# New orders around expert 2's first weights and in the tail of a state-space and mixture-of-experts layer

### What does this kernel compute?

```python
xn = layernorm(x)                                   # x: 4 x 256 x 256
# s = state-space block of xn
zxbcdt = xn @ W_in.T                                # z, xBC, dt
xBC = silu(depthwise_conv4(xBC) + b_conv)           # -> x, B, C
Y = ssd(x * softplus(dt + dt_bias), -exp(A_log) * dt, B, C) + x * D
y = Y * silu(z)
s = (y * rsqrt(mean(y * y) + EPS) * norm_w) @ W_out.T
# mixture of 8 experts, two per token, 256 slots each
scores = softmax(xn @ wg); gates, idx = top_2(scores), normalised
h  = gelu(disp[e] @ fc1_w[e] + fc1_b[e])            # 256 x 256 @ 256 x 1024
eo = h @ fc2_w[e] + fc2_b[e]                        # 256 x 1024 @ 1024 x 256
moe[token] = sum of gate * eo over its two experts
return x + s * silu(moe)
```

### What does the change do?

In SyncE's order the load of expert 2's first weights moves behind the transposes of expert 1's rows and of the second half of the normalised tokens. ScalarE squares these weights after expert 1's GELUs, TensorE sums the squares after projection 6, and VectorE convolves projection 5 ahead of expert 2's scale. In step 1 TensorE sums expert 3's squares two blocks ahead of the end of expert 1's first half of second products, and ScalarE scales the output weights after expert 3's high part. In the tail the first half of expert 7's rows goes ahead of the last masks, the last row sums go behind the first product of output projection 2, and the sums of tiles 4 and 5 with x go from VectorE to GpSimd.

```diff
@@ -390,12 +390,12 @@
             turn_xn(0)
             sp.dma_start(wout[:, :, :], w_out_t.rearrange("(h p) d -> p h d", p=P)).then_inc(wout_loaded, 16)
-            sp.wait_ge(w1_split, 1)
-            load_w1(2)
             sp.wait_ge(decay_t_ready, 1)
             sp.dma_start(decay_dram, decay_t[:, :]).then_inc(decay_stored, 16)
             turn_slots(1)
             turn_xn(1)
+            sp.wait_ge(w1_split, 1)
+            load_w1(2)
             sp.wait_ge(w1_split, 2)
             load_w1(3)
@@ -432,13 +432,10 @@
             for i in range(3):
                 t = slice(2 * i, 2 * i + 2)
-                if i < 2:
-                    sp.wait_ge(early_out, i + 1)
-                else:
-                    sp.wait_ge(out_ready, 1)
+                sp.wait_ge(early_out, i + 1)
                 sp.dma_start(out_v[:, t, :], moe[:, t, :]).then_inc(stored, 16)
             for c in range(2):
-                sp.wait_ge(out_ready, c + 2)
+                sp.wait_ge(out_ready, c + 1)
                 sp.dma_start(out_v[:, 6 + c:7 + c, :], moe[:, 6 + c:7 + c, :]).then_inc(stored, 16)
             sp.wait_ge(stored, 80)
@@ -516,7 +513,7 @@
                 scatter(e)
             pool.wait_ge(x_reloaded, 16)
-            for i in range(2):
+            for i in range(3):
                 t = slice(2 * i, 2 * i + 2)
                 pool.wait_ge(product_ready, 2 * i + 2)
@@ -673,7 +670,6 @@
 
             gelus(0)
-            square_w1(2)
             first_tap(3)
             first_tap(4)
@@ -686,27 +682,29 @@
                     bias_rows(2)
                 if e == 0:
+                    square_w1(2)
+                    first_tap(5)
                     act.wait_ge(moe_cleared, 16 * TOKENS // (4 * P))
                     act.wait_ge(gates_known, 1)
                     bias_rows(0)
+                    first_tap(6)
                 if e == 1:
                     square_w1(3)
-                    scale_wout()
                 if e + 2 < E:
                     high_w1(e + 2)
+                if e == 1:
+                    scale_wout()
                 if e + 1 in SPLIT:
                     high_w2(e + 1)
                 if e == 0:
-                    first_tap(5)
-                    first_tap(6)
                     conv_silu(0)
                     conv_silu(1)
                     for j in range(2, 5):
                         conv_silu(j)
+                    A.activation(nothing[:, 1:2], nothing[:, 0:1], ACT.Gelu)
                     first_tap(8)
                     first_tap(9)
-                    A.activation(nothing[:, 1:2], nothing[:, 0:1], ACT.Gelu)
                 if e == 1:
                     bias_rows(1)
@@ -1065,11 +1063,11 @@
                 V.tensor_tensor(gsum[:, :], gsq[:, 0, :], gsq[:, 1, :], ALU.add).then_inc(gsum_ready, 1)
 
-            def expert_rows(e):
+            def expert_rows(e, halves):
                 u = e % 2
                 dve.wait_ge(eo_biased, CH * (e + 1))
                 dve.wait_ge(dve_steps, chained[0])
-                for h in range(CH):
+                for h in halves:
                     dve.wait_ge(fc2_psum, e * CH + h + 1)
                     gate_now = (back_gate if e in SPLIT else slot_gate)[:, h, e:e + 1]
@@ -1127,6 +1125,8 @@
                 if e == 3:
                     sum_heads(0)
+                if e == 0:
+                    convolve([5])
                 if e + 2 < E:
                     scales(e + 2)
@@ -1140,15 +1140,17 @@
                     low_w1(e + 2)
                 if e == 0:
-                    convolve([5])
                     convolve([6])
                 if e == 2:
                     scan_mix(1)
-                if e == E - 1:
-                    finish_mix(b)
                 if e == E - 2:
                     low_w2(e + 1)
-                expert_rows(e)
+                if e < E - 1:
+                    expert_rows(e, range(CH))
+                else:
+                    expert_rows(e, [0])
+                    finish_mix(b)
+                    expert_rows(e, [1])
                 if e == 0:
                     for j in (7, 8, 9):
@@ -1167,7 +1169,6 @@
             for t in range(6):
                 multiply(t)
-            add_x(4, 6)
             for t in (6, 7):
                 multiply(t)
@@ -1327,6 +1328,8 @@
                 dst, rows = bank[FC1_BANKS[h]][:, 0:DM], slice(h * P, (h + 1) * P)
                 for f in range(FT):
+                    if (e, h, f) == (1, 0, FT - 2):
+                        weight_squares(3)
                     if e in SPLIT:
                         if f % 2 == 0:
@@ -1378,6 +1381,8 @@
                     tokens = slice(c * P, (c + 1) * P)
                     for h in range(HT):
+                        if (b, c, h) == (2, 0, 1):
+                            row_sums(SEQS - 1)
                         last = T.matmul(out_rows(b, c), gs[b][:, h, tokens], wout[:, h, :],
                                         start=(h == 0), stop=(h == HT - 1))
@@ -1417,7 +1422,7 @@
                 if e + 1 < E:
                     fc1(e + 1, range(CH))
-                    if e not in (1, 3):
+                    if e not in (0, 1, 3):
                         weight_squares(e + 2)
                     if e in (4, 6):
@@ -1427,13 +1432,12 @@
                     project_x(5)
                     project_x(6)
+                    weight_squares(2)
                 if e in (2, 3, 5):
                     mixed((e - 1) // 2)
                 if e == 0:
                     project_x(7)
-                if e == 1:
-                    weight_squares(3)
                 if e == 3:
                     row_sums(0)
@@ -1446,7 +1450,6 @@
             mixed(SEQS - 1)
             out_proj(1)
-            row_sums(SEQS - 1)
             out_proj(2)
             out_proj(SEQS - 1)
```

### What did one profiled run look like?

The page is one execution under the profiler, slowest core; times in us unless marked ns, Lnnn a source line. Parts: engine busy times, 40 slices in busy tenths (PEclk is TensorE's granted clock), DMA queues, the critical chain, the costliest instruction groups (busy, mean ns, idle before and its releaser), DMA issues.

```text
span 180.2 us, 3180 instructions
## 1 busy us (share of the span) xinstructions
PE 171.2 (95%) x1113; PEld 138.4 (77%) x1113; DVE 134.8 (75%) x324; ACT 132.8 (74%) x221; POOL 59.9 (33%) x70
## 2 busy tenths in 40 slices
PE   5899989998999999999999999999999999999992
PEld 6767445584857678889888898888899888889781
DVE  0783999899929799390997067699967889896685
ACT  2257799989898589999989899489799467071150
POOL 7198004730300077133038012600280330336050
PEclk9999999999999999999999999999999999999999
DMA  4899996464899999899979943995392280052546
GB/s 142 283 419 408 374 159 179 139 254 87 155 314 302 163 376 210 233 314 307 162 216 286 289 60 68 283 274 165 105 246 29 68 223 0 2 57 33 120 158 218
DMA packets 34896, 35.50 MB, mean 197 GB/s; under 512 B 14040, under 2 KB 30912, under 8 KB 34880
## 3 DMA queue, kind: packets, MB, share of 16 engines
q1 hardware_dynamic: 30944, 30.83, 61.5%
q0 software_dynamic: 3072, 4.14, 15.2%
q10 hardware_dynamic: 864, 0.33, 0.9%
HBM read 26.94 MB, written 5.26 MB: 179 GB/s over the span
## 4 chain that ended last, share of the span: by engine, by line
PE 60%; DVE 12%; DMA 11%; issue 7%; ACT 4%; POOL 2%; SPq 1%; POOLq 0%; DVEq 0%; ACTq 0%
PE bank L1338 21%; PE bank L1313 19%; PE bank L1217 4%; DMA slots<-xn_rows,gather_i 3%; PE bank L1368 3%; PE bank L1334 3%; DMA x_sb<-x 2%; DMA moe_rows<-eo,row_i 2%; DMA w<-moe_rows 2%; PE bank L1381 2%; POOL slots L487 2%; PE bank L1188 2%; DVE hid L888 2%; PE bank L1369 1%; DMA slots_t<-slots 1%
## 5 line engine op out<-in xcount | busy, mean ns | idle before, releaser
L1313 PE MATMUL bank<-slots_t,w1s 128*128 128x256 f16 x384 | 44.3, 273 | 1.0 <-DMA slots_t<-slots 0.5
L508 POOL DMA_INDIRECT moe_rows<-eo,row_i x16 | 27.5, 1721 | 47.1 <-DVE eo L1075 44.3
L1338 PE MATMUL bank<-w,hid 128*128 128x256 f32 x192 | 43.1, 380 | 0.0
L1313 PEld LDWEIGHTS bank<-slots_t,w1s 128*128 128x128 f16 x384 | 37.2, 99 | 7.2 <-DMA slots_t<-slots 1.0
L635 ACT ACTIVATE hid<-bank,b,fc_back 128x256 f32<-128x256 f32 x64 | 34.8, 572 | 10.0 <-PE bank L1313 6.7
L1338 PEld LDWEIGHTS bank<-w,hid 128*128 128x128 f32 x192 | 35.9, 190 | 4.8
L487 POOL DMA_INDIRECT slots<-xn_rows,gather_i x16 | 17.9, 1118 | 51.6 <-DMA slots_t<-slots 41.5
L979 DVE SCALAR_TENSOR_TENSOR w1s<-w,to_half,w1s 128x2048 f16<-128x2048 f32 x8 | 18.7, 2344 | 5.7 <-ACT w1s L570 5.7
L994 DVE SCALAR_TENSOR_TENSOR conv<-bank,taps,conv 128x510 f32<-128x510 f32 (+2 forms) x30 | 21.8, 744 | 0.9
L570 ACT ACTIVATE w1s<-w,to_half 128x2048 f16<-128x2048 f32 x8 | 16.1, 2008 | 0.6 <-DVEq L939 0.6
L551 ACT ACTIVATE w1s<-w 128x2048 f16<-128x2048 f32 x8 | 15.2, 1895 | 0.0
(11 more groups left out here) (203 smaller groups left out, 260.4 us busy)
## 6 DMA issues: line engine op xcount, KB each, us to landing
w<-fc_w SPq DMA_DIRECT2D x16, 1024.0 KB, 7.1
decays<-decay_rows SPq DMA_DIRECT2D x4, 512.0 KB, 5.7
x_sb<-x SPq DMA_DIRECT2D x2, 512.0 KB, 5.8
moe_rows<-eo SPq DMA_DIRECT2D x2, 512.0 KB, 12.4
b<-fc_b SPq DMA_DIRECT2D x8, 128.0 KB, 8.1
xn_rows<-xh SPq DMA_DIRECT2D x2, 512.0 KB, 8.2
w<-x SPq DMA_DIRECT2D x1, 1024.0 KB, 5.6
w<-moe_rows SPq DMA_DIRECT2D x4, 256.0 KB, 3.3
```

Source lines behind the costliest of these rows:

```text
L508: G.indirect_dma_start(out=moe_dram, out_offset=bass.IndirectOffsetOnAxis(ap=row_i[:, h, e:e + 1].bitcast(U32), axis=0), in_=eo[:, u, h, : ...
L1313: last = T.matmul(dst, w1s[:, e % 2, a, k, f * P:(f + 1) * P], slots_t[:, e % 2, b, k, :], start=(k == 0 and (a, b) == PRODUCTS[0]), stop= ...
L1338: last = T.matmul(dst, hid[:, e % 2, f, rows], w2[:, e % 3, f, :], start=(f == 0), stop=(f == FT - 1))
```

### How fast was the old version?

| what | value |
|---|---|
| time, median of 3 runs | 181.63 us (181.62 to 181.76) |
| the profiled execution: its own time, its span | 181.99 us, 180.2 us |
| busy, share of the span: TensorE, VectorE, ScalarE, GpSimd | 95%, 75%, 74%, 33% |
| load of one expert's weights (1,024 KB), issue to landing, median | 7.1 us |
| ScalarE pass over an expert's first weights: squares (L551), high part (L570), mean | 1895 ns, 2008 ns |
| VectorE pass for the low part (L979), mean | 2344 ns |
| one convolution instruction on VectorE (L994), mean; three to a projection | 744 ns |
| granted TensorE clock over the whole span | full |

### Did it help?

Change in run time: +2.2%.

The kernel took 185.34 us (median of four runs, 185.15 to 186.78) against 181.62 us before: ratio 1.0219, 95% interval 1.0173 to 1.0266. It is slower, clear of the noise, and by more than the range of the prediction allowed. The profiled execution took 185.15 us with a span of 183.4 us, 3.2 us longer than the span before. The profiled execution of before (181.99 us) was 0.37 us over its median and that of the changed kernel 0.19 us under, which is why the spans differ by less than the medians (3.2 and 3.7 us). Ratios and their intervals leave out executions in a slower state, in which the granted clock is lower and the time some per cent longer; the medians given for ten runs count them.

The account below looks back on a forecast made before the run. TensorE was taken to bound most of the span, with a ScalarE and VectorE chain nearly as late around steps 0 and 1. 181.6 + 2.0 (front) - 0.4 (tail) gave about 183.2, shaded to 183.0 us, between 181.2 and 184.4.

Parts of the forecast that it names:

- Direction: Whole kernel: slower by over 0.2% with chance 0.70, within 0.2% 0.12, faster by over 0.2% 0.18.
- The front on VectorE: Steps 0 and 1: serial chain ends expert 2's low part near 61.3 instead of 55.3 us; about 2 us delay left.
- TensorE's wait for the squares: Behind projection 6: TensorE waits about 1.4 us for expert 2's squares, which end near 53 us.
- What the late load does: Expert 2's weights: load goes out near 45 us and lands near 51 us, where squares had started at 41.47 us.
- The forecast's way out: Load lands by 49.4 us; TensorE keeps its 0.9 us, VectorE's delay is nearly absorbed; about 181.0 us, no own chance given.
- behind them TensorE has no gaps: After expert 3's first products: TensorE has no gaps to win back the delay of about 2 us.
- The tail: End of kernel: VectorE loses a 1.05 us addition, the last product still waits for TensorE; about 0.4 us won.

### Why was the prediction right in direction and wrong in size?

The main cause: work of ScalarE and VectorE in steps 0 and 1 was moved to places where TensorE ends up waiting for what stands behind it, and TensorE, which has almost no idle time later (in the kernel before it is busy from 80 to 142 us without a gap), could not win the delay back. The largest single part is ScalarE's scaling of the output weights: with it alone put back, the kernel took 184.07 instead of 185.34 us. Of the 3.2 us by which the profiled span grew, 1.80 us were lost by the time that expert 3's first products started (80.28 instead of 78.48 us), 0.95 us more between them and the mixing behind them (state-space products that start at 86.61 instead of 83.86 us), and 0.45 us in the tail.

- Direction. A slower kernel was forecast, 183.0 us (its sum gave 183.2, shaded down with no reason given); it took 185.34 us against 181.62 us, outside the range of 181.2 to 184.4.
- The front on VectorE: right in its steps, with some luck in the size. The forecast was that expert 2's squares would end near 53 us, the low part near 61.3 us, and that about 2 us would be left at expert 3's first products. The squares ended at 52.83 us, the low part at 60.87 us, and 1.80 us were left. But 0.30 us of them went with the scaling of the output weights, which the forecast doesn't count: with it put back the first products started at 79.98 us. TensorE's wait for the squares was 1.92 us and not 1.4.
- What the late load does: overrated. The forecast's way out, a load that lands in time for the squares, was to bring the kernel to 181.0 us. With the load put back ahead of the transposes the squares started right behind the GELUs, TensorE's wait of 1.92 us for them vanished, and the kernel still took 184.69 us: squares, tap, convolution, scale, high and low part still stood in series, and the low part began only 0.47 us earlier. With the new order of squares, taps and convolution alone put into the kernel before, whose load is early, the ratio was still 1.0043 (1.0008 to 1.0077), and the first products started 0.81 us late. Of the 1.80 us, tried one at a time, the order makes up 0.81, the load 0.57 and the scaling 0.30; these need not add up, and the rest of 0.12 us stays open. Not tried alone were the earlier sum of expert 3's squares and the table load that the change puts ahead of two first taps.
- ScalarE's scaling of the output weights: the step that failed by being left out. The forecast had "behind them TensorE has no gaps" but no new wait. The change moves 1.69 us of ScalarE work from idle time ahead of expert 3's high part to behind it, where the copies and GELUs queue; TensorE waited 0.72 us for a GELU and was 0.95 us later by the mixing. With the scaling alone put back the wait was gone, the mixing started 1.25 us earlier and the kernel took 184.07 us, 1.27 us less.
- The tail: the other step that failed, with the wrong sign. The forecast was 0.4 us won, because TensorE's last block would end earlier and VectorE would lose an addition. Both happened (0.33 us on TensorE), and VectorE's last sum ended only 2.23 us later than before while TensorE had come to the tail 2.76 us late. But the addition that went to GpSimd ended at 180.03 us, and SyncE sends the stores in order: tile 6, ready at 178.92 us, was sent at 180.48 us, and the last store by 181.43 us, 2.97 us later than before. The tail's changes alone, on the kernel before, gave 1.0055 (1.0023 to 1.0086); without the sums on GpSimd they gave 1.0012 (0.9977 to 1.0047), nothing either way. In the traces, from the start of expert 7's second products to the end of the span, the tail takes 22.74 us before, 23.18 in the changed kernel, 23.14 with the tail's changes alone and 22.85 without the sums on GpSimd. So the tail loses about 0.4 us, and most of it, about 0.3 us, comes with the sums on GpSimd; the times of the two runs don't part them.
- The clock: it was not forecast, and in this stretch it didn't matter. Behind the wait for the squares TensorE's granted clock was 0.75 and 0.69 for two stretches of 3 us and the next block took 5.39 instead of 3.62 us. With the wait filled by products the clock stayed full, the block took 3.70 us, and expert 3's first products started at 80.27 us all the same, for they wait for expert 1's rows, which come at the end of VectorE's chain. That run took 185.50 us.

The terms that were missed or had the wrong sign (0.95 us on ScalarE, and 0.45 us lost instead of 0.4 us won in the tail) come to 1.8 us of trace, and with the forecast of 183.0 us to about 184.8 us. Of the remaining 0.5 us, most is the difference between the profiled executions, which the trace is of, and the medians.

### What carries over to other kernels?

Before work is moved on an engine, see whether it leaves idle time that it filled for nothing: 1.69 us of ScalarE work cost nothing in a gap and over 1 us behind it. A step that feeds a chain through several engines should stand where its input is there, not where its own engine is free, since the chain's length and not the engine's load sets the later start. When a result goes to another engine to be finished, follow the order in which the queue sends the results out: the slowest one holds back those that are ready.

### What did the runs show of the hardware?

A wait of 1.92 us on TensorE was followed by a mean granted clock of 0.75 and then 0.69 over 6 us in the profile of the changed kernel, and a wait of 1.63 us at the same place, in the run with the output weights scaled as before, by a full clock from 53 to 59 us. What made the difference, the 0.29 us or something else, no run here shows. The Trainium skill's page "TensorE: Matmul & The Clock Gate", section "What's actually happening", has the array's clock at one of two levels, 1.2 or 2.4 GHz, by how busy TensorE has been. The rows agree as far as they go: the two means lie between half and full clock, and a block of eight float32 products (16 in the row's count) took 5.39 us where it takes 3.62 at full clock, and 3.70 when TensorE was kept busy ahead of it.

An indirect gather issued beside the load of 1 MB of weights was slow to land: the transposes that wait for it start at 40.20 us in the kernel before and at 39.95 us in the changed kernel with the load put back, but at 36.85 us in the changed kernel, where the load goes out later.
